# Inverse transform, half of the centering and the low parts of the windows moved behind the v products of a strip

### Which function is being tuned?

```python
hidden = conv1x1(x, hid_w, hid_b)                  # 48 -> 144 channels
dw = depthwise_3x3(hidden) + dw_b
q, k, v = jnp.split(dw, 3, axis=1)
qf = jnp.fft.rfft2(patch(q))                       # patches of 8 x 8
kf = jnp.fft.rfft2(patch(k))
out = jnp.fft.irfft2(qf * kf, s=(8, 8))
out = channel_layernorm(out, ln_w, ln_b)           # over the 48 channels
x2 = conv1x1(v * out, out_w, out_b)
# then: x + conv1x1(concatenate([x1, x2]), last_w, last_b)
```

### What was edited?

The inverse transform of a strip (o0 to o2) stands behind v0 to v2 of the same strip, no longer behind s1, s4 and s7 of the next. The first half of the sums and of the centering (a0, b0) goes behind v1 and v2, and the four low window parts (w0 to w3 on VectorE) behind v0. The other steps are spaced anew. TensorE waits for the centering of the strip before ahead of o0. GpSimd's order of one round becomes normalize, residual, band.

```diff
-        PLAN = {"s0": ["t0"], "s1": ["o0"], "s3": ["t1"], "s4": ["o1"], "s5": ["t2"], "s7": ["o2"], "s8": ["t3"],
-                "s10": ["f0"], "s11": ["f1"], "s13": ["f2"], "s14": ["f3"]}
-        PLAN_ACT = {"s1": ["x0"], "s4": ["x1"], "s6": ["x2"], "s7": ["c0"], "s9": ["x3"], "s10": ["c1"],
-                    "s12": ["r0"], "s14": ["r1"], "s15": ["w0"], "q0": ["w1"], "q1": ["w2"], "q2": ["w3"]}
-        PLAN_DVE = {"s5": ["a0"], "s6": ["b0"], "s8": ["a1"], "s9": ["b1"], "s10": ["e0"], "s11": ["f0"],
-                    "s12": ["e1"], "s14": ["f1"], "q0": ["f2", "w0"], "q1": ["f3", "w1"], "q2": ["w2", "y0"],
-                    "q3": ["w3"], "q4": ["y1"]}
+        PLAN = {"s1": ["t0"], "s3": ["t1"], "s5": ["t2"], "s7": ["t3"], "s9": ["f0"], "s11": ["f1"], "s13": ["f2"],
+                "s15": ["f3"], "v0": ["o0"], "v1": ["o1"], "v2": ["o2"]}
+        PLAN_ACT = {"s0": ["c0"], "s2": ["x0"], "s3": ["c1"], "s4": ["x1"], "s5": ["r0"], "s6": ["x2"], "s7": ["r1"],
+                    "s8": ["x3"], "q0": ["w0"], "q2": ["w1"], "q3": ["w2"], "q4": ["w3"]}
+        PLAN_DVE = {"s1": ["a1"], "s2": ["b1"], "s4": ["e0"], "s6": ["e1"], "s10": ["f0"], "s12": ["f1"],
+                    "q0": ["f2"], "q1": ["f3", "y0"], "q2": ["y1"], "v0": ["w0", "w1", "w2", "w3"], "v1": ["a0"],
+                    "v2": ["b0"]}
...
+                    elif kind == "o" or kind in "ab" and n == 0:
+                        if k is not None:
+                            steps[kind](k, n)
...
-                    scale_band(k0)
-                    scale_band(k0 + 1)
-                    scale_band(k0 + 2)
-                    normalize(k0)
-                    with pool.Fori(2, NPR - 1) as j:
-                        scale_band(k0 + j + 1)
-                        scale_residual(k0 + j - 2)
+                    for j in range(3):
+                        scale_band(k0 + j)
+                    with pool.Fori(1, NPR - 2) as j:
                         normalize(k0 + j - 1)
-                    for j in (NPR - 1, NPR):
-                        scale_residual(k0 + j - 2)
+                        scale_residual(k0 + j - 1)
+                        scale_band(k0 + j + 2)
+                    for j in range(NPR - 2, NPR + 1):
                         normalize(k0 + j - 1)
-                    scale_residual(k0 + NPR - 1)
+                        scale_residual(k0 + j - 1)
...
                     if n == 0:
                         after_final_sums(pe, NFIN * (k - 1))
+                        after(pe, d_dve, NCH * k)
                         after(pe, qk_dve, 6 * (k + 1))
```

### What does the profiler show before the change?

One profiled execution on the slowest core, in us unless ns is written; L12 is line 12 of the kernel. 1 busy time (PEld: TensorE's weight loads), 2 busy tenths in 40 slices (PEclk: granted clock), 3 DMA queues, 4 the chain that ended last, 5 costly groups with the idle time before them and its releaser, 6 DMA issues.

```text
span 14296.1 us, 447228 instructions
## 1 busy us (share of the span) xinstructions
PE 10561.6 (74%) x177420; PEld 7276.4 (51%) x177420; DVE 9584.8 (67%) x16014; ACT 6976.8 (49%) x11762; POOL 5704.9 (40%) x4371
## 2 busy tenths in 40 slices
PE   2127777776788888878888887788888878888887
PEld 1114444443555555555555555555555555555555
DVE  7875555554677777767777776677777757777776
ACT  1002222222556555646555655555555656555655
POOL 0000000000555555545555554555555545555554
PEclk9998888888899999989999999899999989999999
DMA  7841111111444444444444444444444444444444
GB/s 301 319 157 54 53 53 54 54 54 47 74 81 78 84 84 80 80 72 79 84 82 80 81 84 77 74 82 80 82 84 81 78 73 79 84 83 81 79 84 76
DMA packets 1552065, 1267.58 MB, mean 89 GB/s; under 512 B 41437, under 2 KB 1467864, under 8 KB 1535448
## 3 DMA queue, kind: packets, MB, share of 16 engines
q1 hardware_dynamic: 1551748, 1264.51, 41.4%
q10 hardware_dynamic: 200, 1.29, 0.0%
HBM read 930.10 MB, written 335.54 MB: 89 GB/s over the span
## 4 chain that ended last, share of the span: by engine, by line
PE 33%; DVE 21%; issue 11%; ACT 7%; DVEq 1%; DMA 1%; POOL 1%; ACTq 0%; SPq 0%; POOLq 0%
PE banks L1150 16%; PE banks L1142 8%; DVE hidden_lo L1365 6%; PE banks L1208 5%; ACT hidden_hi L1270 5%; DVE prod L1372 4%; PE banks L1184 4%; DVE wins_lo L1330 3%; DVE d L1338 3%; DVE u_sum L1334 2%; ACT kspec L1276 1%; DVE y L1350 1%; DVE var L1343 1%; ACT vpix L1283 1%; DVE ot L1360 1%
## 5 line engine op out<-in xcount | busy, mean ns | idle before, releaser
L1150 PE MATMUL banks<-hidden_lo,G_hi 101*128 101x64 f16 x36864 | 3784.4, 200 | 1101.3 <-DVE prod L1372 698.2
L1365 DVE SCALAR_TENSOR_TENSOR hidden_lo<-banks,hidden_hi 100x576 f16<-100x576 f32 x4096 | 3039.8, 754 | 2267.4 <-ACT hidden_hi L1270 2245.7
L1150 PEld LDWEIGHTS banks<-hidden_lo,G_hi 101*128 101x128 f16 x36864 | 3514.7, 107 | 1292.0 <-DVE prod L1372 810.2
L1150 PE MATMUL banks<-hidden_hi,G_hi 101*128 101x64 f16 x36864 | 3763.2, 199 | 0.0
L1150 PE MATMUL banks<-hidden_hi,G_lo 101*128 101x64 f16 x36864 | 3761.8, 199 | 0.0
L1150 PEld LDWEIGHTS banks<-hidden_hi,G_hi 101*128 101x128 f16 x36864 | 3533.7, 107 | 7.6 <-issue 7.6
L1150 PEld LDWEIGHTS banks<-hidden_hi,G_lo 101*128 101x128 f16 x36864 | 3535.0, 107 | 0.0
L1270 ACT ACTIVATE hidden_hi<-banks 100x576 f16<-100x576 f32 x4096 | 2609.1, 650 | 1142.0 <-PE banks L1142 1133.6
L1003 POOL TENSOR_SCALAR band<-raw,in_a_cur 113x258 f32<-113x258 f32 x2560 | 2413.1, 959 | 1417.3 <-DVE wins_lo L1330 1293.6
L1142 PE MATMUL banks<-hid_cur_hi,wins_lo 49*128 49x144 f16 x16384 | 1781.3, 232 | 1030.8 <-DVE hidden_lo L1365 778.5
L1142 PEld LDWEIGHTS banks<-hid_cur_hi,wins_lo 49*128 49x128 f16 x16384 | 807.6, 95 | 2911.7 <-DVE hidden_lo L1365 2185.6
(11 more groups left out here) (202 smaller groups left out, 16773.4 us busy)
## 6 DMA issues: line engine op xcount, KB each, us to landing
xs<-in_x_dram SPq DMA_DIRECT2D x128, 2048.0 KB, 7.4
xa<-in_x_dram SPq DMA_DIRECT2D x512, 512.0 KB, 9.0
out_dram<-ot SPq DMA_DIRECT2D x512, 512.0 KB, 5.9
raw<-in_x_dram SPq DMA_DIRECT2D x496, 481.9 KB, 7.5
mixed<-local_scratch SPq DMA_DIRECT2D x512, 128.0 KB, 8.3
local_scratch<-y SPq DMA_DIRECT2D x192, 204.0 KB
xl<-in_x_dram SPq DMA_DIRECT2D x128, 216.0 KB
local_scratch<-y SPq DMA_DIRECT2D x128, 206.0 KB
```

The source lines that it names most:

```text
L1150: last = nc.tensor.matmul(to, G[g][:, ch, columns], hidden[h][:, o, :], start=n == 0, stop=n == 2)
L1365: v.scalar_tensor_tensor(hidden_at(1, m), hidden_from(m), 1 / HID_SCALE, hidden_at(0, m), ALU.mult, ALU.subtract).then_inc(s1_dve, 1)
```

### How fast was the old version?

| What | Value |
|---|---|
| median of three runs | 14294.48 us |
| the profiled execution: time, span | 14298.14 us, 14296.1 us |
| busy: PE, DVE, ACT, POOL | 74%, 67%, 49%, 40% |
| granted TensorE clock, mean | 0.931 |
| chain that ended last: PE, DVE, issue, ACT | 33%, 21%, 11%, 7% |
| low part of a window group (L1330, DVE) | x1024, mean 1202 ns |
| low part of hidden values (L1365, DVE) | x4096, mean 754 ns |
| final product (L1208, PE) | x2048, mean 680 ns |

### What happened to the run time?

The edit cost 1.5% of the run time.

The kernel with the change takes 14521.17 us (median of four, 14519.09 to 14531.27), the kernel before on the same chip 14298.66 us. The ratio is 1.0154, 95% interval 1.0141 to 1.0167: slower by 1.5%, outside the range that was forecast.

The account below looks back on a forecast made before the run. Nothing was taken as full; step order bounds the strip. Gains of 2.1 and 1.9 us less 2.0 us added net 2.0, taken as 1.7 us times 256, 435 us: 13,860 us, range 13,560 to 14,180 us.

Parts of the forecast that it names:

- denser TensorE work may lower it: Whole strip: denser TensorE work may lower the granted clock of 0.93; the gain was taken as 1.7 us a strip.
- a small discount: Whole strip: net 2.0 us at full clock taken as 1.7 us, as TensorE-bound stretches gain less at clock 0.93.
- the row for the s blocks: s blocks: TensorE 17.9 and VectorE 17.7 us busy of 23.0; nothing full, the order of inserted steps costs the time.
- The q blocks: q and v blocks: moving VectorE's low window parts out returns 2.1 of the 2.8 us that TensorE is held up.
- The inverse products behind the v blocks: v blocks: three inverse products of 1.01 us each move where TensorE has no idle time, adding 2.0 us.
- The filled wait: After the v blocks: the third inverse product fills the wait for the v copies, so 2.0 us are added.
- The s blocks: s blocks: three products and two VectorE steps go, final products spaced evenly; 1.22 instead of 1.34 us a block, 1.9 less.
- GpSimd's scaling of the residual: GpSimd: scaling the residual ahead of band and next normalizing, it ends some 1 us ahead of the second product with v.
- the way that the prediction named to the slower side: Second product with v: VectorE waits for GpSimd, s blocks keep 1.34 us; 1 us a strip more, 14,550 us; slower 0.12.

### Why was the prediction wrong?

**The main cause: the change made TensorE's clock fall in every strip.** A strip is 16 s blocks (windows to hidden values), six q blocks (spectra) and three v blocks (v in pixels). The change took two of the inverse products (1.01 us each) out of the first 8 us of the s blocks. TensorE is then busy for 4.66 us of them instead of 7.30 us, and its clock drops to 1.2 GHz, for 10.3 us in the strip looked at and for 13.3 us a fall on average. The mean granted clock went from 0.931 to 0.849. With unread products put back into that place alone, the changed kernel ran at 0.948 and took 13993.24 us instead of 14521.17 us; the same products eight blocks later left the clock at 0.849 and cost 677 us. In the old order, with only the low window parts moved, cutting the inverse products to an eighth of their columns brought the clock from 0.946 to 0.876 and made the kernel 2.8% slower. So, against the same order with the clock held up, the falls cost at least 528 us, 3.7% of the kernel before. Without them, and with the extra products to carry, the changed kernel is 2.2% faster than the one before, within the range that was forecast; with them it is 1.5% slower.

**The step that failed: "denser TensorE work may lower it".** The prediction took the clock for a small discount, from 2.0 to 1.7 us a strip, and for the opposite reason: that more work would lower it. It had no term for a stretch from which work was taken. Denser work was not the danger. With two v products instead of three for each channel, or with the gaps back in the q blocks, the clock stayed at 0.841 and 0.845. The prediction had the row for the s blocks, TensorE busy 17.9 of 23.0 us, and read it as room; at least 528 us, 2.1 us a strip, hung on it. The Trainium skill has the rule that fits, in "TensorE: Matmul & The Clock Gate", Part 1: "the default state is throttled, and activity releases the throttle". This case's trace agrees: 252 of the 266 falls begin in the thin first 8 us of the s blocks, and in the strip looked at none in the 17.1 us of tight work ahead of them.

**The q blocks: right, sized a little low.** Moving VectorE's four low window parts out was estimated to give back 2.1 of 2.8 us. The blocks went from 12.3 to 9.7 us, 2.6 us. That part alone, in the old order, made the kernel 6.0% faster (13452.47 us). There the q blocks took 9.4 us, and the 2.9 us saved, times 256 strips, are 742 of the 858 us. The rest fits the clock, 0.946 instead of 0.931 (634 us at half clock instead of 1161 us), though no run separates it. In the new order the same part was worth less: with the window parts put back among the q blocks the kernel took 15142.97 us, 622 us more than the changed kernel, and the clock was low either way (0.845 and 0.849).

**The inverse products behind the v blocks: the cost was sized too low.** The prediction added 2.0 us, since the third product would fill the wait for the copies of v. The stretch grew by 2.6 us (4.8 to 7.4), the length of all three products at some 0.9 us each. The filled wait can only show in the s blocks behind it, and there another came in its place: ScalarE's list has the square (c0) between the high parts of s0 and s1, and the chain of waits of the changed kernel runs through it:

```profile
7037.70 0.83 ACT sq L1293
7038.54 0.55 ACT hidden_hi L1271
```

**The s blocks: the gain was sized too high.** The prediction gave 1.9 us for taking three products and two VectorE steps out and for the even spacing. With the clock held up by the extra products they went from 22.8 to 22.0 us, 0.8 us; without the extra products it might be more. A likely reason, not tested by a run of its own, is in the waits from 5400 to 14200 us: the roots of the variances (r) come one block behind the sums that they need (e), so ScalarE stands still for VectorE, 269.5 us where it was 3.8 us.

```profile
ACT rstd L1299 <- DVE var L1344: 269.5, 406, 0.8
```

Put together, the strips that ran at full clock throughout took 39.95 us before and 39.14 us in the changed kernel with the extra products: 0.8 us less, where the prediction had 2.0 us. With the window parts alone moved they took 37.05 us. So moving the inverse products is a loss at full clock too: from the window parts alone (13452.47 us) to the changed kernel with the clock held (13993.24 us) it is 541 us, an upper bound, as the extra products are in it. The sum in parts, against 14310.40 us: 858 us less by the window parts, 541 us more by the inverse products and the new order, 528 us more by the clock; together 211 us more, which is the measured 1.5% (222.5 us in the pair timed side by side). Room for VectorE's work under longer v blocks, for which the inverse products would have served, wasn't needed: with the windows alone VectorE ended the window parts at 7078.3, 0.3 us behind the v blocks, and then stood idle for 1.6 us.

**GpSimd: right, with more room than counted.** The prediction let GpSimd's scaling of the residual, now ahead of the band and the next normalizing, end some 1 us ahead of the second product with v. That wait did not reach VectorE. In the changed kernel the last step of the second normalizing starts at 7061.24, and the product with v that needs it at 7067.38:

```profile
7061.24 1.81 POOL L1025 TENSOR_TENSOR d<-d,ln_b 128x768 f32<-128x768 f32 x1 [0.18 <-POOL d L1022]
...
7067.38 0.95 DVE L1351 TENSOR_TENSOR y<-d,vpix 128x768 f32<-128x768 f32 x1
```

That is 4.3 us of room, part of it from the slow s blocks; with the clock held up it is about 3.3 us. So the way that the prediction named to the slower side, VectorE waiting for GpSimd at that product, was not the one taken, although its 14,550 us came close to the 14521.17 us: that is a coincidence.

### What carries over to other kernels?

Read TensorE's idle time in a stretch also for its clock: what fills a thin stretch may be holding the clock up, and moving it elsewhere can cost more than the work itself. Before moving such work, look at the stretch it leaves, at the first microseconds of it rather than at the mean, and test with unread products in its place. When a change has two parts, one run of each part alone is worth more than the sum on paper: here one part gave 6.0% and the other lost 5.8%. The two do not simply add up: the first was worth 858 us in the old order and 622 us in the new.

### What did the runs show of the hardware?

A kernel got 528 us faster by 24 added TensorE products a strip, and another got 372 us slower when TensorE work was left out. The clock fell without a long pause of TensorE: in the changed kernel its longest waits ahead of the fall at 7044.4 are about 1 us, between short blocks. TensorE's timeline there (in brackets, the idle time before an instruction and what ended it):

```profile
7041.45 0.24 PE L1142 MATMUL banks<-hid_cur_hi,wins_lo 49*128 49x144 f16 x2 [0.39 <-DVE hidden_lo L1366]
...
7042.98 0.24 PE L1142 MATMUL banks<-hid_cur_hi,wins_lo 49*128 49x144 f16 x2 [0.98 <-DVE hidden_lo L1366]
...
7044.27 0.96 PE L1199 MATMUL banks<-identity,y 128*96 128x128 f32 x4 [0.74 <-ACT mixed L1308]
```

And it did not come back at once with work: TensorE was busy 9.39 of the 10.3 us at half clock. What exactly tips it was not measured, and how much of the 528 us the extra products themselves take back stays open.
